# Perceiver attention inside a two-layer kernel: another order within the programs of TensorE, ScalarE and VectorE

**Trace summary.** How to read it: one execution, slowest core, us unless ns; L and a number is a source line. 1 busy time by engine, 2 the same in 40 slices (tenths; PEclk the granted TensorE clock), 3 DMA queues, 4 the chain that set the end, 5 groups by cost and what they waited for, 6 DMA issues and landing times.

```text
span 934.3 us, 13333 instructions
## 1 busy us (share of the span) xinstructions
PE 784.2 (84%) x4290; PEld 560.2 (60%) x4290; DVE 662.5 (71%) x1773; ACT 468.6 (50%) x894; POOL 291.3 (31%) x308
## 2 busy tenths in 40 slices
PE   2999998999899999689975798899975619999990
PEld 2854784387449644477853465576744518888870
DVE  5689579867886678855537565658689686777766
ACT  3578566656656772223332426463532407777750
POOL 3010010021002001365526770434332063766730
PEclk9999999999999999999997999899987558999995
DMA  7101002000000000759957210000000512645618
GB/s 246 46 8 39 1 1 68 1 1 1 24 1 1 24 1 0 293 181 291 305 115 244 83 35 1 0 24 1 24 0 1 200 53 62 247 172 201 222 55 277
DMA packets 47795, 82.90 MB, mean 89 GB/s; under 512 B 5648, under 2 KB 36368, under 8 KB 47472
## 3 DMA queue, kind: packets, MB, share of 16 engines
q1 hardware_dynamic: 39664, 60.15, 18.9%
q0 software_dynamic: 7632, 20.85, 7.6%
q10 hardware_dynamic: 432, 1.05, 0.3%
HBM read 60.14 MB, written 21.89 MB: 88 GB/s over the span
## 4 chain that ended last, share of the span: by engine, by line
PE 53%; DVE 16%; issue 12%; ACT 9%; POOL 6%; DMA 4%; SPq 0%; DVEq 0%; POOLq 0%; ACTq 0%
PE acc_psum L645 9%; PE ring_psum L633 7%; PE ring_psum L880 3%; PE ring_psum L818 2%; PE ring_psum L1028 2%; PE ring_psum L899 2%; PE ring_psum L830 2%; PE acc_psum L818 2%; PE ring_psum L1050 2%; DVE prod L2251 2%; PE ring_psum L602 2%; PE ring_psum L575 2%; ACT h_parts L1702 2%; POOL rowhot L1208 1%; ACT h L1700 1%
## 5 line engine op out<-in xcount | busy, mean ns | idle before, releaser
L1411 ACT ACTIVATE probs<-ring_psum,mbias,rkey 128x512 f32<-128x512 f32 x128 | 89.8, 777 | 38.8 <-issue 21.4
L1857 DVE TENSOR_TENSOR psums<-psums,probs 128x1024 f32<-128x1024 f32 x72 | 88.1, 1224 | 15.6 <-ACT probs L1411 9.6
L645 PE MATMUL acc_psum<-probs,vals 128*64 128x512 f32 x384 | 96.3, 606 | 2.9 <-ACT probs L1411 2.9
L1208 POOL TENSOR_SCALAR rowhot<-iota,rrow 128x128 f16<-128x128 f32 x32 | 22.6, 724 | 193.8 <-DVE rtile L1949 193.8
L1297 POOL DMA_INDIRECT y_choices<-y,y_to x40 | 42.6, 1064 | 47.3 <-DVE y L2447 38.2
L1228 POOL DMA_INDIRECT xg<-h_rows,source x47 | 44.6, 950 | 34.4 <-PE ring_psum L810 30.1
L645 PEld LDWEIGHTS acc_psum<-probs,vals 128*64 128x64 f32 x384 | 23.9, 136 | 50.2 <-issue 41.7
L880 PE MATMUL ring_psum<-ctx_t,uT 128*128 128x512 f32 x100 | 49.9, 639 | 2.8 <-ACT uT L1489 1.6
L1284 POOL DMA_INDIRECT xg<-l_rows,source x40 | 46.7, 1167 | 16.5 <-issue 9.4
L1028 PE MATMUL ring_psum<-eT_parts,w_parts 128*128 128x320 f32 x288 | 47.1, 317 | 3.7 <-issue 2.3
L1028 PEld LDWEIGHTS ring_psum<-eT_parts,w_parts 128*128 128x128 f32 x288 | 43.4, 192 | 7.7 <-issue 5.9
(11 more groups left out here) (421 smaller groups left out, 2076.9 us busy)
## 6 DMA issues: line engine op xcount, KB each, us to landing
w<-in_w SPq DMA_DIRECT2D x32, 512.0 KB, 7.0
y_rows<-ysb SPq DMA_DIRECT2D x47, 128.0 KB, 4.4
ctx_in<-in_ctx SPq DMA_DIRECT2D x8, 512.0 KB, 3.8
e_gu<-in_e_gu SPq DMA_DIRECT2D x1, 4096.0 KB, 14.2
ctx_t<-in_ctxT SPq DMA_DIRECT2D x8, 512.0 KB, 5.7
ctx_n<-in_ctx SPq DMA_DIRECT2D x8, 512.0 KB, 5.5
y_choices<-zeros SPq DMA_DIRECT2D x1, 4096.0 KB, 16.0
y_both<-y_choices SPq DMA_DIRECT2D x16, 256.0 KB, 6.0
```

What stands on the lines that cost most here:

```text
L645: last = pe.matmul(acc_psum[h * DH0:(h + 1) * DH0, m % 2, :], vals[:, j, (2 * p + h) * DH0:(2 * p + h + 1) * DH0], probs[:, n % NPROB, h, ...
L1411: act.activation(probs[:, n % NPROB, h, :], ring.bank(key), ACT.Exp, bias=lbias[:, :] if j < TB else mbias[:, b, j - TB:j - TB + 1], scale ...
L1857: dve.tensor_tensor(dst, dst, src, ALU.add).then_inc(psums_added, 1)
```

**Timings so far.**

| what | value |
|---|---|
| median of 3 runs (range) | 929.79 us (928.85 to 937.19) |
| profiled execution: own time / span | 936.08 us / 934.3 us |
| granted TensorE clock over the span | 0.93 |
| PE busy | 784.2 us (84%) |
| DVE busy | 662.5 us (71%) |
| ACT busy | 468.6 us (50%) |
| POOL busy | 291.3 us (31%) |
| chain that ended last: PE / DVE / issue / ACT / POOL / DMA | 53% / 16% / 12% / 9% / 6% / 4% |
| dearest group of PE: L645 (weighing), 384 matmuls | 96.3 us busy, 2.9 us idle before |
| dearest group of DVE: L1857 (sums), 72 | 88.1 us busy, 15.6 us idle before |

**Task.**

```python
x = x + perceiver_attention(ctx_1024, layernorm(x), mask, ...)   # the stage that is changed
x = x + moe_sigmoid_top2(layernorm(x), ...)                      # 16 experts + a shared one; its routing runs inside that stage
x = x + strided_attention(layernorm(x), ctx_1024, ctx_1024)
x = x + attention_and_moe_with_capacity(x, ...)

# perceiver_attention, 4 batches, 512 queries, 512 + 1024 keys, 4 heads of 64
xn, ln = layernorm(ctx), layernorm(latents)
q, kv  = ln @ W_q, concat([xn @ W_kv, ln @ W_kv])
sim    = rmsnorm(q) * scale @ rmsnorm(k).T        # masked
out    = softmax(sim) @ v @ W_out + b_out

# routing of moe_sigmoid_top2
scores = sigmoid(x @ gate_w.T);  w, idx = top_k(scores, 2);  w = 2.5 * w / sum(w)
```

**Modification.** Nothing is computed otherwise; operations change places within their engine's program.

- Pair 0: expert turns (PE, ACT) and router two key tiles later.
- Pair 1, VectorE: `choose` after tile 3 in place of 6; `normalize_attention(b, 0)` after tile 7 in place of 4.
- End of a batch: the turns of group g + 4 go ahead of the last weighing on PE, and their evacuations ahead of the last denominators on ACT and DVE.
- Start of a batch, DVE: `evac_turned(g + 2)` after `key_sums(g)` and `query_norms(b)`.
- Start of the kernel, DVE: the constants first, and `evac_turned(0)` between the two sets of statistics.

```diff
@@ TensorE
                         if j or p:
                             weigh_two(b, p, j - 2)
-                        if j == 6 and p == 0 and b:
+                        if j == 8 and p == 0 and b:
                             if b == 1:
                                 pe.wait_ge(wb_loaded, 48)
                             expert_norm_transposes(b - 1)
-                        if j == 8 and p == 0 and b:
+                        if j == 10 and p == 0 and b:
                             router(b - 1)
 ...
                         if j == 10 and p == 1 and b:
                             ranks(b - 1)
+                if b + 1 < B:
+                    transposes(g + 4)
                 weigh_two(b, 1, KT0 - 2)
                 denominators(b, 1)
                 if b + 1 < B:
-                    transposes(g + 4)
                     project_keys(g + 3)
@@ ScalarE
                         exps(b, p, j)
-                        if j == 7 and p == 0 and b:
+                        if j == 9 and p == 0 and b:
                             expert_norm_turned(b - 1)
-                        if j == 9 and p == 0 and b:
+                        if j == 11 and p == 0 and b:
                             router_exp(b - 1)
 ...
                 if b + 1 < B:
+                    evac_turned(g + 4)
                     take_denominators(b, 1)
-                    evac_turned(g + 4)
                     keys(g + 3)
@@ VectorE
             dve.wait_ge(consts_made, 1)
+            (the eight operations that make gqk, gbound, lbias and mbias)
             norm_stats(1, 0)
+            evac_turned(0)
             norm_stats(2, 1)
-            evac_turned(0)
             norm_inverses(0, 2, False)
             norm_apply(1, 0)
             key_low(0)
             evac_turned(1)
             norm_apply(2, 1)
-            (the same eight operations)
             for b in range(B):
                 g = 3 * b
                 query_sums(b)
-                evac_turned(g + 2)
                 key_sums(g)
                 query_norms(b)
+                evac_turned(g + 2)
                 key_low(g + 1)
 ...
-                        if j == 4 and p == 1:
+                        if j == 3 and p == 1 and b:
+                            choose(b - 1)
+                        if j == 7 and p == 1:
                             normalize_attention(b, 0)
-                        if j == 6 and p == 1 and b:
-                            choose(b - 1)
                         if j == 11 and p == 1 and b:
                             place_choices(b - 1)
+                if b + 1 < B:
+                    evac_turned(g + 4)
                 normalize_attention(b, 1)
                 if b + 1 < B:
-                    evac_turned(g + 4)
                     key_low(g + 3)
```

More of the change, by code:

```diff
@@ L1971, in _ @@
             dve.wait_ge(consts_made, 1)
-            norm_stats(1, 0)
-            norm_stats(2, 1)
-            evac_turned(0)
[L1975 to L1979, removed]
             link(dve.tensor_tensor(gqk[:, :], col("gamma_q"), col("gamma_k"), ALU.mult))
@@ L1991, in _ @@
             dve.tensor_scalar(flat, flat, lbias[:, 0:1], None, ALU.add).then_inc(exp_consts_ready, 1)
+            norm_stats(1, 0)
+            evac_turned(0)
+            norm_stats(2, 1)
+            norm_inverses(0, 2, False)
+            norm_apply(1, 0)
+            key_low(0)
+            evac_turned(1)
+            norm_apply(2, 1)
             for b in range(B):
```

**Outcome.** Faster: a run takes 1.6% less time than it did.

| | before | after |
|---|---|---|
| median (range) | 931.78 us (928.85 to 937.19) | 919.18 us (914.87 to 921.67) |
| profiled execution: own time / span | 936.08 / 934.3 us | 914.87 / 913.1 us |
| PE busy / DVE busy in the span | 784.2 / 662.5 us | 772.0 / 663.5 us |
| last matmul of the last weighing starts (end of the changed stage) | 358.7 us | 343.9 us |

The ratio on record is 0.9842, 95% interval [0.9806, 0.9877]: 14.7 us faster; the two medians lie 12.6 us apart. In the two profiled executions the changed stage ends 14.8 us earlier.

The account below looks back on a forecast made before the run. TensorE was taken as nearly always busy in the changed stage, with only seams where VectorE is late to win: 2 + 4 + 0.5 + 1 = 7.5 us, taken as 6, so 929.8 - 6 = 923.8 us, range 917.5 to 930.5.

Parts of the forecast that it names:

- the end of the second pair of heads: End of pair 1: choice at tile 3, inversion at 7; 1.5 to 2 us in batches 1 and 2, 0.5 in batch 3.
- the start: Kernel's start: low part of first turned group about 1.8 us earlier; next norm not ready sooner, so about 0.5 us stays.
- the queries: Start of each batch: query norms come 1.5 us earlier, worth 0.3 us a batch, about 1 us.
- waits that would come up behind: Waits behind the moved operations take back some of the 7.5 us sum, so 6 us is taken.
- the turns of the next layer's input: Expert turns, two tiles on: scores fill the gap behind the norm; 0.5 to 1 us for batches 1 to 3, about 2.
- the turns of the next batch's context group: End of pair 1: next turns, 1.09 us, fill what is left ahead of the last weighing; counted within the 4 us.
- The other side: Early turns hold two of six banks; later inversion delays each batch's end by 1 to 2 us: about 934 us.

**Why the prediction was right about the way and too small by more than half.**

The forecast was 923.8 us, 6 us off the 929.8 us known then; the kernel got 14.7 us faster (ratio 0.9842), and its 919.2 us lies inside the range that was given, 917.5 to 930.5 us, measured against a comparison kernel that took 931.8 us in these runs. It gave 0.73 to a change within 1%, and it was 1.6%. The direction was right; two terms of the sum were mis-sized. In the changed stage, the perceiver attention of four batches, the profiled pair of kernels differs by 14.8 us.

**Main cause: VectorE's order in the second pair of heads.** With the choice of experts after key tile 3 in place of 6 and the inversion of the denominators after 7 in place of 4, and nothing else, the kernel took 0.9911 of before, 8.3 us less, and that part of a batch, from its first denominators to its output projection, went from 28.49 to 25.94 us in batches 1 and 2. With these two put back alone, the stage ended 6.0 us later. VectorE is what this part waits for. Before, it waited 1.72 us for an exponential and then put 8 us of inversion and choice nearly back to back in front of the sum of tile 7. Now the choice, which needs nothing from the running batch, fills that wait, and the inversion stands behind the sum of tile 7. `probs`, the buffer of the exponentials, has four slots, so a late sum is a late exponential four tiles on, and then a late weighing. By the Trainium skill, page "VectorE: DVE Perf Modes", section "First, the fixed hardware budget", a reciprocal is an iterative divide that repeats in the pipe; the traces agree in that 512 elements of reciprocal take 3.35 us and 512 of multiplication 0.69 us.

**First step that failed: the end of the second pair of heads, "about 4 us".** It measured 7.4 us, 2.5 us in each of batches 1, 2 and 3 (batch 0 lost 0.3 us, by the moved turns). The prediction saw the late sums and ScalarE's late exponentials, but priced them by the waits that it saw on TensorE: 1.6 us in all ahead of the ranks, and a gap that the moved turns would fill. Of the 2.5 us that a batch won only 1.6 us had been such waits (0.81 and 0.78 us). And it gave batch 3 only 0.5 us because that batch has no turns of a next one. Batch 3 has the choice and the inversion like the others, and the same two waits, at 355.54 and 357.56 us; the rows that the prediction read ended at 345 us.

**Second step that failed: the start, "about 0.5 us", and the queries, "about 1 us".** Both alone made the kernel 0.9925 of before [0.9897, 0.9953], 7.0 us; by whole times this is not told apart from the 8.3 us of the order, by segments of the stage it is the smaller part, 2.8 and 1.8 us. The query norms ahead of an evacuation were worth 0.6 us a batch in place of 0.3: the wait ahead of the turns of the queries went, and the turns behind follow each other without a break. At the start the turns of the first queries came 2.8 us earlier in the changed kernel and 1.5 us in the kernel with these parts alone; the 1.3 us between the two go with the moment at which TensorE first got its full clock, 23.3 us in the one and 28.6 in the other (the turns of the first context group took 1.09 us in the one and 1.97 in the other, 1.91 before). TensorE's waits before 30 us were not less (2.6 us became 1.9 and a new one of 1.7 us); what went is a wait of 0.3 us at the sums of key squares, a wait of 0.7 us at the turns of the queries, and a stretch of 3.4 us at the lower of TensorE's two clocks, 1.2 GHz in place of 2.4. That stretch costs up to 1.7 us. The prediction had no term for the clock. It also took off 1.5 us for waits that would come up behind; no such loss shows in the segments beyond the 0.3 us of batch 0.

TensorE's lower clock near 35 us came with the old start in three profiles of three, and with the new start in none of five. Behind waits of 3.3 to 3.4 us ahead of the turns of the next layer's input it came seven times of eight. The Trainium skill, page "TensorE: Matmul & The Clock Gate", section "What's actually happening", says that the lower rate is the default and that activity releases it. The traces agree for the start, where TensorE stood still for its first 13 us and rose to the full clock at 23.3 to 28.6 us, and for those waits. Six other stretches in the stage stand where TensorE had waited 0.4 us at most.

**Right in its mechanism: the turns of the next layer's input, two key tiles later.** The largest idle time in front of a changed operation, 5.3 us, was discounted to 0.5 to 1 us a batch, about 2 us, because the exponential of tile 7 waits for the sum of tile 3, which stands behind the norm whatever TensorE does. The traces show that wait in both kernels: ScalarE's exponential came 12.0 us after the first weighing of batch 1 before, and 12.2 us after. The segments won 0.5, 0.7 and 0 us in the profiled pair. Put back in the changed kernel, the turns made batch 1 0.7 us longer at the full clock, batch 2 0.45 us shorter, and brought batch 1 a stretch at the lower clock, up to 1.7 us. Over all eight profiles batches 1 and 2 together were 2.0 us shorter with the turns moved, most of it by the clock, which the prediction did not have. That their size came to about the 2 us forecast is therefore partly luck, and batch 3 won nothing.

**Not so: the turns of the next batch's context group, moved ahead of the last weighing.** They were to fill the gap there. With the new order there is no gap; the moved turns only cost 0.1 us a batch, 0.3 in batch 0. The kernel without them and without the other moved turns took 0.982 of before [0.9761, 0.9879], no less of a win than the whole change within that interval. They hold 0.8 us a batch only where the order is left as it was.

**The other side,** turns that hold banks and a later end of each batch, did not show: the output projections of batches 1 and 2 follow their first denominators 2.5 us sooner.

**What stays open.** The profiled pair differs by 14.8 us in the changed stage, and some 3.4 us of that are two stretches at the lower clock that the changed kernel's execution did not have. The one near 35 us belongs to the start; the one at the head of batch 2 (16.14 to 14.58 us) was gone also in kernels with the old start (14.64 and 14.68 us), and came back in another with the new one (15.73 us). What decides which of them a run meets was not tested, nor was what ends the lower clock near 35 us in the new start, the earlier evacuation or the queries. The choice and the inversion were always moved together, so how the 2.5 us a batch divide between them is not shown. The turns of the next layer's input were not put back often enough to tell their 2 us from the spread of the whole times.

**What to carry to other kernels.**

Where an in-order engine both feeds a short ring of buffers and does side work, ask which of its results the ring needs next, and keep long side work from standing in front of it; put the side work that depends on nothing recent into a wait of that engine, and keep two long pieces apart by as many steps as the ring needs to recover. Idle time in front of an operation is no measure of what moving it will win: here the 5.3 us ahead of the moved turns gave 1.2 us in the profiled pair, and an order of VectorE that filled a wait of 1.7 us gave 2.5 us a batch. Take the chain through all engines, repeat the question for each batch, as the one without turns of a next batch won as much, and let the window that is read end where the stage ends.

**What the runs showed of the hardware.**

TensorE's lower clock turns up inside the changed stage in stretches of 3.4 or 6.8 us: in eight profiles 1.4 to 20 us between the first rise and the end of the stage, and 105 to 123 us in the rest of the span. Of the 18 stretches in the stage seven follow a wait of 3.3 to 3.4 us and one a wait of 2.7 us; three stand near 35 us, behind the old start, and six at the heads of batches 1 and 2, with no wait over 0.5 us in the 14 us before them; the last stands behind two waits of 0.8 us. In the changed kernel the executions at a mean clock of 0.941 and 0.937 took 914.87 and 918.01 us, the two at 0.935 took 920.35 and 921.67. So whole times of one kernel spread by 7 us, and parts of 1 to 3 us were told apart here by segments of the timeline, not by the times.

GpSimd held up VectorE at one operation of the new start. VectorE multiplies two rows of 64 elements for `gbound` while GpSimd adds the output bias (after):

```profile
13.17 2.35 POOL L1194 TENSOR_TENSOR x_res<-x_res,rows 128x1024 f32<-128x1024 f32 x1 [3.29 <-DVE xn L1781]
13.27 0.15 DVE L1974 TENSOR_SCALAR gqk<-gqk 128x1 f32<-128x1 f32 x1
13.46 2.15 DVE L1975 TENSOR_TENSOR gbound<-rows 128x64 f32<-128x64 f32 x1
16.64 1.40 DVE L1752 BATCH_NORM_STATS2 st<-ctx_in 128x6 f32<-128x256 f32 x4
```

The operation with one input runs in 0.15 us beside GpSimd's; the multiplication of two rows ends at 15.61 us, just after GpSimd's end at 15.52; at its old place it took 0.22 us. In all five profiles with the new start it takes 2.14 or 2.15 us, in the three with the old one 0.22 or 0.23. The eight operations stand where VectorE had been idle until 15.44 us; held up so, they pushed the context's statistics to 16.64 us, 1.2 us later, and with them the norm for which TensorE now waits 1.7 us. By the Trainium skill, page "GPSIMD Engine Reference", section "1. Specifications", GpSimd shares its interface to SBUF with VectorE and contends with VectorE's operations of two SBUF inputs; these rows agree. No run moved that operation alone.
